# Message products of the last four steps of a chunk made on GpSimd instead of VectorE

**Profile.** The page is one execution under the profiler, slowest core; times in us unless marked ns, Lnnn a source line. Parts: engine busy times, 40 slices in busy tenths (PEclk is TensorE's granted clock), DMA queues, the critical chain, the costliest instruction groups (busy, mean ns, idle before and its releaser), DMA issues. The chain is left out here.

```text
span 5344.5 us, 70511 instructions
## 1 busy us (share of the span) xinstructions
PE 3971.1 (74%) x16155; PEld 2829.7 (53%) x16282; DVE 3281.2 (61%) x7979; ACT 1804.3 (34%) x4997; POOL 2236.2 (42%) x2262
## 2 busy tenths in 40 slices
PE   6877777777777757993975676777675338999998
PEld 4554544454545435883853444444443226777776
DVE  3388888888888775665037777777777882111111
ACT  1333333333333301230322455555553102333332
POOL 2255555555555210000124777777773212333332
PEclk8988899989989767995976788888887559999999
DMA  2555555555555322321135444444442351111111
GB/s 80 185 164 146 146 145 151 152 146 151 147 148 146 84 76 91 96 90 33 39 107 168 113 109 111 110 110 108 109 109 77 110 179 23 31 31 31 31 31 28
DMA packets 316117, 553.54 MB, mean 104 GB/s; under 512 B 63430, under 2 KB 213782, under 8 KB 315856
## 3 DMA queue, kind: packets, MB, share of 16 engines
q0 software_dynamic: 137120, 388.63, 27.7%
q1 hardware_dynamic: 178736, 161.98, 10.0%
HBM read 459.75 MB, written 90.62 MB: 103 GB/s over the span
## 5 line engine op out<-in xcount | busy, mean ns | idle before, releaser
L405 POOL DMA_INDIRECT attend_ring<-kv_rows,all_step_src x880 | 847.5, 963 | 736.6 <-DVE attend_msg L743 517.9
L898 POOL DMA_INDIRECT edge_ring<-head_rows,all_step_src x880 | 867.1, 985 | 281.0 <-issue 255.6
L934 PE MATMUL edge_ps_agg<-edge_msg,edge_sel 128*128 128x264 f32 x1760 | 634.9, 498 | 229.7 <-ACT edge_sel L1019 78.5
L444 PE MATMUL attend_ps_agg<-attend_msg,attend_sel 128*128 128x264 f32 x1760 | 593.4, 444 | 235.7 <-DVE graph_qa L756 144.2
L430 PE MATMUL attend_ps_q<-graph_qa,attend_sel_t 128*128 x1760 | 542.1, 437 | 101.6 <-ACT attend_sel_t L555 98.3
L934 PEld LDWEIGHTS edge_ps_agg<-edge_msg,edge_sel 128*128 128x128 f32 x1760 | 380.1, 239 | 415.6 <-ACT edge_sel L1019 159.5
L2681 DVE TENSOR_TENSOR moe_gl<-moe_ps_h,moe_act 128x341 f32<-128x341 f32 x210 | 107.9, 514 | 776.0 <-PE moe_ps_h L2599 776.0
L444 PEld LDWEIGHTS attend_ps_agg<-attend_msg,attend_sel 128*128 128x128 f32 x1760 | 328.0, 208 | 396.7 <-DVE graph_qa L756 195.5
L2599 PE MATMUL moe_ps_h<-experts_w,moe_xt 128*128 x1680 | 501.1, 451 | 0.6 <-ACT moe_xt L2630 0.6
L756 DVE SCALAR_TENSOR_TENSOR graph_qa<-graph_qa,all_step_same,attend_ps_agg 128x264 f32 x880 | 421.8, 479 | 101.2 <-PE attend_ps_agg L444 89.3
L430 PEld LDWEIGHTS attend_ps_q<-graph_qa,attend_sel_t 128*128 128x128 f32 x1760 | 363.3, 216 | 215.0 <-issue 158.9
(11 more groups left out here) (423 smaller groups left out, 6258.7 us busy)
## 6 DMA issues: line engine op xcount, KB each, us to landing
attend_ring<-kv_rows,all_step_src POOLq DMA_INDIRECT x880, 3.6
edge_ring<-head_rows,all_step_src POOLq DMA_INDIRECT x880
kv_rows<-qkv_kv SPq DMA_DIRECT2D x25, 512.0 KB, 2.9
experts_w<-in_w_t SPq DMA_DIRECT2D x16, 682.0 KB
attend_mask<-run_starts SPq DMA_DIRECT2D x440, 8.1 KB
edge_mask<-run_starts SPq DMA_DIRECT2D x440, 8.1 KB
head_rows<-hds_hh SPq DMA_DIRECT2D x25, 264.0 KB, 2.9
qkv_x<-in_x SPq DMA_DIRECT2D x25, 256.0 KB
```

Of the source, the lines that this page charges most:

```text
L405: nc.gpsimd.indirect_dma_start(ring[:, step % RING1, :], None, g.kv_rows, bass.IndirectOffsetOnAxis(g.step_src[:, step:step + 1], 0)).then ...
L444: nc.tensor.matmul(ps_agg[i % SUM_BANKS][:, 0:AGG], sel[:, q % 2, u % QU, :], msg[:, q % 2, u % QU, :], start=True, stop=True).then_inc(s_ ...
L898: nc.gpsimd.indirect_dma_start(ring[:, n % slots, u, :], None, g.head_rows, bass.IndirectOffsetOnAxis(g.step_src[:, step:step + 1], 0)).th ...
L934: nc.tensor.matmul(ps_agg[i % BANKS][:, 0:AGG], sel[:, q % 2, u, :], msg[:, q % 2, u, :], start=True, stop=True).then_inc(s_agg, 1)
```

**Old kernel.**

- time, median of 3 runs: 5338.6 us (5334.7 to 5340.4)
- profiled execution, its time: 5346.3 us
- its span: 5344.5 us
- mean granted TensorE clock: 0.856
- busy share of the span: TensorE matmul, VectorE, ScalarE, GpSimd: 74%, 61%, 34%, 42%
- 880 gathers of this pass (line 405) on GpSimd: 847.5 us busy, 736.6 us idle before them
- 440 message products (line 743) on VectorE: 298.7 us busy, 679 ns each
- 440 score products (line 651) on VectorE: 297.7 us busy, 677 ns each
- 880 accumulator adds (line 756) on VectorE: 421.8 us busy, 479 ns each

**Computes.**

```python
Q, K, V = ((h @ W).reshape(n, H, HD) for W in (Wq, Wk, Wv))      # n = 6250, H = 8, HD = 32
score = einsum('ehd,ehd->eh', K[src], Q[dst]) / sqrt(HD) + edge_bias
m = segment_max(score, dst)
ex = exp(score - m[dst])
denom = segment_sum(ex, dst)
out = segment_sum(ex / denom[dst] * V[src], dst).reshape(n, 256) @ Wp + bp
```

**Patch.** GpSimd makes the messages of a chunk's last quarter (steps 12 to 15) in one operation over four steps, between the gathers that wait for the chunk's second quarter and those that wait for its third. VectorE makes the other twelve steps' messages in six operations. The semaphore `s_pool_msg` counts GpSimd's operations; `s_msg` now counts six a chunk instead of eight (`PAIRS_DVE`), and TensorE, ScalarE's weight copy and the gathers wait for whichever applies. GpSimd's operation waits for the last quarter's rows to have landed, for the weights, and for TensorE's matmul of step 7, the last reader of the same half of `msg`. Elsewhere the order is unchanged.

```diff
@@ -361,14 +361,14 @@
             m.sem(k) for k in ("off", "rs", "score", "turned", "runs", "row", "v", "carry", "less"))
         s_ends, s_drop, s_grown, s_small, s_shrink, s_prob_t, s_prob = (
             m.sem(k) for k in ("ends", "drop", "grown", "small", "shrink", "prob_t", "prob"))
-        s_weights, s_msg, s_den, s_agg, s_add = (m.sem(k) for k in ("weights", "msg", "den", "agg", "add"))
+        s_weights, s_msg, s_pool_msg, s_den, s_agg, s_add = (m.sem(k) for k in ("weights", "msg", "pool_msg", "den", "agg", "add"))
         s_feat, s_rows = ([m.sem(f"{k}{i}") for i in range(2)] for k in ("feat", "rows"))
         landed = m.sems_of_pool("row", groups)
         block = m.block()
         by_head = lambda t: t.rearrange("p (h u) -> p h u", h=H)
         flat = lambda t: t.rearrange("p h u -> p (h u)")
         queries = qa[:, 1:BLOCKS + 1, 0:D]
-        V_OPS, LOADS, SET_OPS = 7, 11, 4
+        V_OPS, LOADS, SET_OPS, PAIRS_DVE = 7, 11, 4, (CH - QU) // 2
 
         @block.sync
         def _(sp):
@@ -399,12 +399,38 @@
 
         @block.gpsimd
         def _(pool):
-            for step in range(count * CH):
-                if step >= RING1 and step % QU == 0:
-                    pool.wait_ge(s_msg, (step - RING1 + QU) // 2)
-                nc.gpsimd.indirect_dma_start(ring[:, step % RING1, :], None, g.kv_rows,
-                                             bass.IndirectOffsetOnAxis(g.step_src[:, step:step + 1], 0)
-                                             ).then_inc(landed[step // QU % groups], 16)
+            def gathers(group):
+                if group >= groups:
+                    b, q = divmod(group - groups, quarters)
+                    if q == quarters - 1:
+                        pool.wait_ge(s_pool_msg, b + 1)
+                    else:
+                        pool.wait_ge(s_msg, b * PAIRS_DVE + q * 2 + 2)
+                for step in range(group * QU, min(group * QU + QU, count * CH)):
+                    nc.gpsimd.indirect_dma_start(ring[:, step % RING1, :], None, g.kv_rows,
+                                                 bass.IndirectOffsetOnAxis(g.step_src[:, step:step + 1], 0)
+                                                 ).then_inc(landed[group % groups], 16)
+
+            def last_messages(b):
+
+                k = b * quarters + quarters - 1
+                pool.wait_ge(landed[k % groups], (k // groups + 1) * (16 * QU))
+                pool.wait_ge(s_weights, b + 1)
+                pool.wait_ge(s_agg, (k - 1) * QU)
+                first = k * QU % RING1
+                nc.gpsimd.tensor_tensor(msg[:, 1].rearrange("p u (h c) -> p u h c", c=HC)[:, :, :, 0:HD],
+                                        ring[:, first:first + QU, D:2 * D].rearrange("p u (h d) -> p u h d", h=H),
+                                        prob[:, b % 2].rearrange("p h u -> p u h")[:, CH - QU:CH, :].unsqueeze(3)
+                                        .to_broadcast([P, QU, H, HD]), ALU.mult).then_inc(s_pool_msg, 1)
+
+            for group in range(groups):
+                gathers(group)
+            for b in range(count):
+                for q in range(quarters):
+                    if q == quarters - 2:
+                        last_messages(b)
+                    if groups + b * quarters + q < count * quarters:
+                        gathers(groups + b * quarters + q)
 
         @block.tensor
         def _(pe):
@@ -437,8 +463,10 @@
                     if u % QU == 0:
                         pe.wait_ge(s_rs, b * quarters + q + 1)
                         pe.wait_ge(s_den, b * quarters + q + 1)
-                    if u % 2 == 0:
-                        pe.wait_ge(s_msg, i // 2 + 1)
+                    if u == CH - QU:
+                        pe.wait_ge(s_pool_msg, b + 1)
+                    elif u % 2 == 0 and u < CH - QU:
+                        pe.wait_ge(s_msg, b * PAIRS_DVE + u // 2 + 1)
                     if i >= SUM_BANKS:
                         pe.wait_ge(s_add, i - SUM_BANKS + 1)
                     nc.tensor.matmul(ps_agg[i % SUM_BANKS][:, 0:AGG], sel[:, q % 2, u % QU, :], msg[:, q % 2, u % QU, :],
@@ -583,7 +611,8 @@
             def weights_of(a):
                 act.wait_ge(s_prob, a + 1)
                 if a >= 2:
-                    act.wait_ge(s_msg, (a - 1) * CH // 2)
+                    act.wait_ge(s_msg, (a - 1) * PAIRS_DVE)
+                    act.wait_ge(s_pool_msg, a - 1)
                 nc.scalar.activation(prob[:, a % 2].rearrange("p h u -> p (h u)"), prob_e, ACT.Copy).then_inc(s_weights, 1)
 
             for s in range(2):
@@ -809,11 +838,9 @@
                 of(b, add, at, 9)
                 of(c, product, 6)
                 of(b, add, at, 10)
-                of(b, messages, 6)
                 of(b, add, at, 11)
                 of(c, product, 7)
                 of(b, add, at, 12)
-                of(b, messages, 7)
                 of(b, add, at, 13)
                 of(c, dot, 3)
                 of(b, add, at, 14, 15)
```

**Forecast.** The prediction took VectorE, with short hand-overs to and from TensorE, as the bound. Saving 1.0 us less 0.25 for blocking by GpSimd gave 0.75 us a chunk, over 54 chunks 41 us: 5298 us, range 5262 to 5345.

**Effect.** Change in run time: -1.1%.

The changed kernel took 5279.9 us (median of 6 runs, 5266.9 to 5283.3), against 5338.3 us (5330.4 to 5340.4) for the kernel before: 58.4 us less. The ratio is 0.9890, with a 95% interval of 0.9877 to 0.9902. The profiled execution took 5290.5 us, with a span of 5288.7 us, at a mean granted clock of 0.855 (0.856 before).

What follows compares the result with a forecast made beforehand.

Steps and rivals of the forecast that it cites:

- VectorE bounds it: In the first graph's pass, VectorE, busy 342 of 400 us (86%), with short hand-overs to and from TensorE, sets the pace.
- The size, 1.0 us a chunk: Two of eight message products leave VectorE, so each chunk's end comes about 1.2 us earlier, of which 1.0 was kept.
- The collision, 0.25 us a chunk: GpSimd's product, still reading SBUF, holds up VectorE's next two-operand product: 0.35 us worked out, 0.25 taken off the saving.
- The hole in GpSimd's wait: GpSimd's 2 to 3 us product mostly fills its 3.43 us idle after step 7, delaying gathers by less than 1 us.
- The strongest way to the other side: GpSimd's product takes 5 us, blocks VectorE's product 3 us, adds 1.5 us or more a chunk: 5420 us; slower given 0.15.

**Why the prediction was right, and where its reasoning was wrong.**

The forecast was 5298 us with a range of 5262 to 5345 and a 0.75 chance of faster; measured were 5279.9 us. The direction and the order of the gain were right: 41 us were forecast and 58 us measured. The account behind it had its main step only partly right.

**Main cause.** The kernel is faster mainly because the messages of a chunk's last four steps are ready when TensorE reaches them, and less because VectorE has less to do. Before, VectorE made them just in time, between the adds of steps 10 to 13, and TensorE waited for both products; its waits for messages before sum matmuls were 56.9 us over the pass and are now 6.3 us. From step 10 to step 15 TensorE took 7.21 us before and 5.96 us after. When VectorE made the same four steps' messages itself, in one operation of 1.20 us ahead of the add of step 8, without any help of GpSimd, the time was 0.9920 of before (0.9898 to 0.9941), against 0.9890 for the change. When two products of the removed size were put back on VectorE for nobody's use, the time was 0.9924 (0.9898 to 0.9949). When GpSimd made the messages but one gather later, so that TensorE again waited for them, the time was 0.9989 (0.9979 to 0.9999), with VectorE as free as in the change.

**What the clock does in it.** TensorE's granted clock alternates in this pass between 2.4 and 1.2 GHz. Turns that ran wholly at 2.4 GHz fell from 27.21 us (5 of 49 turns, within 0.03 us of each other) to 26.44 (11 turns, all but two within 0.02), by 0.77, of which 0.71 us are TensorE's wait before step 12. With the two products put back on VectorE such a turn took 26.78 us, with the early product on VectorE 26.93. So there VectorE's relief is worth 0.34 to 0.49 us, and the earlier messages without it 0.28 to 0.43. The rest goes by the clock. Before the change it was at 1.2 GHz after step 10 in 17 of 49 turns, and with the product one gather later in 23; in every kernel with the messages in time it was so in none. The waits of TensorE and this low clock come and go together; that the one brings the other was not tested by itself. And both kernels with a busy VectorE spent 4.5 us a turn at 1.2 GHz, against 5.6 before and after the change, which is how they kept most of the gain. Why they did is open.

**"VectorE bounds it" (the step that was only partly right).** The prediction took VectorE's 86% busy time as the bound and priced the change by what leaves VectorE, 1.2 us a chunk cut to 1.0. VectorE was as busy with the two spare products (345 of 400 us) and with the early product (346) as before the change (342), and both kernels kept most of the gain. Busy time did not bind by its full length: 1.2 us of it cost 0.34 to 0.49 us of a turn at full clock. The rest is the order in which VectorE's work came, and the clock. At a chunk's end TensorE and VectorE hand each step back and forth over two sum banks, and a product between two adds delays TensorE. The trace said so: the matmul of step 12 waited 0.87 us for a message. The prediction quoted that wait and then did not price by it, and it had no term for the clock. In the kernel's time, VectorE's relief is worth what lies between the change and the two kernels without it: 0.0030 to 0.0034 of 5334 us, 16 to 18 us, by point values whose intervals overlap.

**The size, 1.0 us a chunk.** It was nearly exact: a turn fell from 29.09 to 28.10 us, 0.99 us. That was luck in part, since the time between two starts on VectorE (twice 0.60) and the two waits of TensorE happen to be alike. The two waits gave 0.70 us between steps 11 and 12 and 0.42 between 13 and 14 (at full clock 0.71 and 0.05), less the 0.3 us by which the first steps of the turn came later in the trace of the changed kernel, at a lower clock.

**The collision, 0.25 us a chunk (the mis-sized term).** GpSimd's product takes 1.97 to 2.25 us, within the 2 to 3 us forecast, and the two engines do exclude each other. But the product starts 0.1 to 0.3 us before one product of VectorE ends and is over about 0.1 us before the next begins, so it holds up none in the steady turns. (The working of the prediction came to 0.35 us and its sum took 0.25, without a reason.) Cut to 32 elements in place of 1024 it left the time as it was (0.9903 against 0.9890). With the term at zero the sum is 1.0 x 54 = 54 us, and the pass became 52.8 us shorter. Where the last 4 to 6 us between these and the 58.4 us of the medians come from, the runs don't tell.

**The hole in GpSimd's wait.** This was right: the product fills the 3.43 us in which GpSimd waited, of which 1.04 remain, and the gathers suffer no harm.

**The strongest way to the other side.** It needed a GpSimd product of 5 us. Its mechanism is real: with GpSimd's product made twice, 4 us in a row, VectorE's next product took 2.40 us and the kernel 5427.9 us, close to the 5420 named; that it was so close was luck in part, since of the 2.6 us that a turn grew 0.9 went with a lower clock, which the prediction did not have. At its true length the product stays just clear of that.

**What to carry to other kernels.**

When an operation moves from a busy engine to an idle one, ask first whether it is the engine's time or the moment of the result that counts: look for the consumer's wait that it ends. If it is the moment, moving the operation forward on its own engine, where the buffer is free already, may bring most of the gain; here that was 0.8 of 1.1 per cent, with no second engine. Where the granted clock alternates, compare turns at the same clock as well as the whole: here the two put the shares of the two causes quite differently. And where a product on GpSimd runs beside VectorE operations that read two SBUF operands, fit it into the gap between them, and check its length against the gap: here the product ended 0.1 us before the next one began and cost nothing, and twice its length cost 1.7 us a turn, and 0.9 us more that went with a lower clock.

**What the runs showed of the hardware.**

GpSimd's product of two SBUF operands took 1.97 to 2.25 us for 1024 elements of a partition, against 1.20 us for the same operation on VectorE, and 0.30 to 0.71 us for 32 elements. Its shown length depends on its neighbour: 1.98 us where it started 0.1 us before the end of VectorE's product, 2.15 where it started 0.3 us before. The Trainium skill, page "GPSIMD Engine Reference", section "Elementwise — side-by-side cycle accounting", gives a float add of 2048 elements on GpSimd as 1.96 times as long as on VectorE; here the product takes 1.6 to 1.9 times.

The exclusion of the two engines shows in the trace of the changed kernel as well, at the ends of the pass, where the timings are not those of the steady turns: in the last two turns, where a product of VectorE beside GpSimd's took 0.98 and 0.89 us, and most of all in the first:

```profile
304.80 2.66 DVE L772 TENSOR_TENSOR attend_msg<-attend_ring,attend_prob 128x512 f32<-128x512 f32 x1
304.92 1.98 POOL L421 TENSOR_TENSOR attend_msg<-attend_ring,attend_prob 128x1024 f32<-128x1024 f32 x1
```

VectorE's product is shown from 304.80 and GpSimd's from 304.92, yet it is VectorE's that ends last, at 307.46, 0.56 us after GpSimd's 306.90. So the operation whose start the trace shows first was not the first to be done. VectorE's score products, which read one operand from PSUM, overlapped GpSimd's product in nearly every turn (52 of 55) and took 0.67 us, as elsewhere.
